# MLP weights and first scatter tables issued ahead of attention's last stores, table sum ahead of the second layer's low halves

### What is the reference?

```python
xn = layernorm(x)
# MLP: edge attributes are summed per destination token, divided by their count
summed = segment_sum(edge_attr, dst, 6250)            # 106250 edges x 64
count = segment_sum(ones, dst, 6250)
agg = summed / maximum(count, 1.0)
h = relu(concat([xn, agg]) @ W1 + b1)                 # (512 + 64) -> 1024
gnn = xn + h @ W2 + b2                                # 1024 -> 512
# attention: q, k, v per head; sums over all tokens give factors per token;
# then heads are mixed within each token, and W_out is applied
mix = attention(xn, W_qkv, b_qkv, W_out, b_out)
x = x + gnn + mix
# expert: one of 16 is chosen from the mean token
x = x + gate * (layernorm(x) @ We[idx] + be[idx])
```

### What was edited?

On SyncE, `preload` is called within the loop over attention's blocks, at the last block and ahead of the store of the last full block, and it also waits for the edge sums and issues the six tables of block 0. On VectorE the sum of block 0's tables and the division stand ahead of the wait for attention's stores; of the second layer's low halves one follows that wait, and the other comes behind the low half of the turned mean.

```diff
@@ attend, sp_program, loop over the blocks
+            if b + 1 == NB:
+                me.preload(sp)
             if b:
                 store(b - 1)
...
-        me.preload(sp)
         store(NB - 1)
@@ gnn
     def preload(sp):
         sp.wait_ge(before.mixed, FULL * before.STEPS)
         weights.load(sp)
+        edges.all_summed(sp)
+        load_tables(sp, 0, BT)
@@ gnn, sp_program (load_tables itself is moved out, unchanged)
-        edges.all_summed(sp)
-        load_tables(0, BT)
         before.over(sp)
         sp.dma_start(b1[:, :], c.b1).then_inc(b1_in, 16)
@@ gnn, dve_program
         dve.wait_ge(before.mixed, FULL * before.STEPS)
         weights.split_lo(dve, 0, 2)
-        before.over(dve)
-        weights.split_lo(dve, 2, 4)
         add_tables(0, BT)
         divide_sums(0, BT)
+        before.over(dve)
+        weights.split_lo(dve, 2, 3)
         split_agg(0, 0, BT)
+        weights.split_lo(dve, 3, 4)
         dve.wait_ge(b1_in, 16)
         add_pre(0, 0, BT, 0)
```

More of the change, by code:

```diff
@@ L1884, in gnn_stage, with load_tables @@
     WHOLE_BLOCKS = FULL * CH
+    def load_tables(sp, b, n):
+        edges.block_landed(sp, b)
+        for t in range(TABLES):
+            if n == BT:
+                sp.dma_start(agg_raw[:, t, :, :], c.table[t][bass.ds(b * BT, n), :]
+                             .rearrange("(s p) e -> p s e", p=P)).then_inc(table_in, 16)
+            else:
+                sp.dma_start(agg_raw[0:n, t, 0, :], c.table[t][bass.ds(b * BT, n), :]
+                             ).then_inc(table_in, 16)
     def preload(sp):
@@ L1944, in sp_program @@
         sp.wait_ge(agg_step, 1)
-        load_tables(1, BT)
+        load_tables(sp, 1, BT)
         sp.dma_start(c.gate_w[:, :, :], c.w_gate.rearrange("(c p) e -> p c e", p=P)).then_inc(c.gate_in, 16)
@@ L1952, in sp_program @@
         sp.wait_ge(agg_step, 5)
-        load_tables(2, BT)
+        load_tables(sp, 2, BT)
         for b in range(NB):
@@ L1964, in sp_program @@
                 sp.wait_ge(agg_step, b * 4 + 9)
-                load_tables(b + 3, sizes[b + 3])
+                load_tables(sp, b + 3, sizes[b + 3])
             if 0 < b < NB - 1:
```

### Where does the old version spend its time?

The page is one execution under the profiler, slowest core; times in us unless marked ns, Lnnn a source line. Parts: engine busy times, 40 slices in busy tenths (PEclk is TensorE's granted clock), DMA queues, the critical chain, the costliest instruction groups (busy, mean ns, idle before and its releaser), DMA issues. The chain is left out here.

```text
span 2092.2 us, 31150 instructions
## 1 busy us (share of the span) xinstructions
PE 1857.4 (89%) x10776; PEld 1497.0 (72%) x10776; DVE 1221.7 (58%) x3872; ACT 636.3 (30%) x1522; POOL 1323.1 (63%) x850
## 2 busy tenths in 40 slices
PE   2799999999999999788874898898958999997798
PEld 1688888888888888644433676777746888886686
DVE  3644453444434343177854676766758888884675
ACT  1423332223322232111112444434333434343210
POOL 4888888888888888768887877777888100000000
PEclk9999999999999999876586899998989999999899
DMA  8977888777777777799799999999979777653884
GB/s 291 229 147 149 148 160 156 151 144 153 148 163 149 139 142 129 156 256 199 141 301 213 212 198 220 218 224 198 229 157 221 235 224 222 210 172 112 302 287 153
DMA packets 501056, 400.77 MB, mean 192 GB/s; under 512 B 355604, under 2 KB 368148, under 8 KB 500900
## 3 DMA queue, kind: packets, MB, share of 16 engines
q1 hardware_dynamic: 378836, 369.73, 61.0%
q0 software_dynamic: 119952, 28.99, 21.7%
q10 hardware_dynamic: 2112, 0.07, 0.1%
HBM read 244.05 MB, written 154.62 MB: 191 GB/s over the span
## 5 line engine op out<-in xcount | busy, mean ns | idle before, releaser
L297 POOL DMA_INDIRECT table<-edge_ring,edge_row x831 | 1312.2, 1579 | 311.4 <-issue 228.1
L237 DVE SCALAR_TENSOR_TENSOR edge_sel<-edge_dst_all,edge_dst_f,upper 128x128 f32<-128x128 int16 x831 | 318.0, 439 | 93.1 <-PE edge_sum L249 75.0
L365 PE MATMUL pr_out_bank<-pr_norm_xT_hi,pr_w_hi 128*128 128x512 f32 (+1 forms) x832 | 327.6, 394 | 0.0
L365 PE MATMUL pr_out_bank<-pr_norm_xT_lo,pr_w_hi 128*128 128x512 f32 (+1 forms) x832 | 319.3, 384 | 0.0
L365 PE MATMUL pr_out_bank<-pr_norm_xT_hi,pr_w_lo 128*128 128x512 f32 (+1 forms) x832 | 318.6, 383 | 0.0
L249 PEld LDWEIGHTS edge_sum<-edge_attr,edge_sel 128*128 128x128 f32 x1662 | 230.5, 208 | 79.3 <-DVE edge_sel L237 49.7
L249 PE MATMUL edge_sum<-edge_attr,edge_sel 128*128 128x65 f32 x1662 | 236.9, 291 | 42.1 <-DVE edge_sel L237 40.8
L2343 POOL DMA_INDIRECT ex_w_raw<-in_w_exp,ex_row x4 | 5.1, 1266 | 304.2 <-issue 304.2
L365 PEld LDWEIGHTS pr_out_bank<-pr_norm_xT_lo,pr_w_hi 128*128 128x128 f32 x832 | 156.6, 188 | 32.2
L262 ACT ACTIVATE edge_ring<-edge_sum 128x260 f32<-128x260 f32 (+1 forms) x209 | 80.1, 384 | 326.6 <-PE edge_sum L249 255.8
L365 PEld LDWEIGHTS pr_out_bank<-pr_norm_xT_hi,pr_w_lo 128*128 128x128 f32 x832 | 157.0, 189 | 28.4
(11 more groups left out here) (208 smaller groups left out, 3278.2 us busy)
## 6 DMA issues: line engine op xcount, KB each, us to landing
edge_dst_all<-dst SPq DMA_DIRECT2D x103, 256.0 KB
edge_attr<-in_edge_attr SPq DMA_DIRECT2D x103, 256.0 KB
qk_halves<-pr_stage SPq DMA_DIRECT2D x48, 512.0 KB
h_pre_T<-pr_stage SPq DMA_DIRECT2D x48, 512.0 KB
gn_pre<-h_pre_T SPq DMA_DIRECT2D x48, 512.0 KB, 7.0
done<-qk_halves SPq DMA_DIRECT2D x16, 1024.0 KB
table<-edge_ring,edge_row POOLq DMA_INDIRECT x831
pr_norm_x<-in_x SPq DMA_DIRECT2D x12, 1024.0 KB
```

The source lines that it names most:

```text
L237: op = dve.scalar_tensor_tensor(out=self.sel[q][0:rows, j, 0:rows], in0=self.dst_all[k][0:rows, t:t + m * (rows - 1) + 1:m], scalar=self.d ...
L297: pool.indirect_dma_start(self.c.table[t], bass.IndirectOffsetOnAxis(ap=self.row[k][0:rows, j:j + 1], axis=0), self.sums[k][0:rows, j, :], ...
L365: mm = pe.matmul(out, a, c, start=first and i == 0, stop=last and i == n - 1)
```

### How fast was the old version?

| what | us |
|---|---|
| time, median of 3 runs | 2092.01 (2088.13 to 2098.23) |
| profiled execution: its own time | 2093.92 |
| profiled execution: span | 2092.2 |
| PE busy | 1857.4 (89%) |
| DVE busy | 1221.7 (58%) |
| ACT busy | 636.3 (30%) |
| POOL busy | 1323.1 (63%) |
| granted TensorE clock, mean | 0.932 of full speed |

### What was predicted before the run?

TensorE idles at the attention-MLP seam behind VectorE's chain. Starting the first hidden addition 13.9 us earlier, less what waiting for second tables gives back, gains 10.6 to 13.9, about 12 us: 2080 us predicted, between 2073 and 2088.

### Did it help?

New time over old: 0.9959, so close to no change.

The changed kernel took 2086.41 us (median of 15 runs, 2079.85 to 2093.95) against 2092.48 us before (15 runs beside them, 2087.64 to 2103.31). The ratio is 0.9959 with a 95% interval of 0.9946 to 0.9972. By that ratio the change is 8.6 us faster (5.9 to 11.3); the two medians differ by 6.1 us. The time lies inside the forecast range of 2073 to 2088 us, but the gain is less than the 12 us forecast.

What follows compares the result with a forecast made beforehand.

Steps and rivals of the forecast that it cites:

- The early issue: Between attention and MLP: weights can leave about 1523.4 and first tables about 1535.8, into a nearly empty DMA queue.
- The first hidden addition 13.9 us sooner: On VectorE at the seam: the MLP's first hidden addition starts near 1557.3 instead of 1571.20.
- The last store landing 3 us after its issue: At attention's end: the stores land about 3 us after issue, near 1549, instead of 13 us after.
- What is given back: Before the second sum: second tables, queued behind h_pre loads, land by 1571; VectorE wants them at 1567.7.
- the sum's own gain of 10.6 to 13.9 us: At the seam: the net gain after part is given back, between 10.6 and 13.9 us, about 12.
- the next class: Whole kernel's time within 0.5% of before, given a chance of 0.38.
- The way to slower: Six table issues take 12.43 us ahead of the stores, which land at 1562; time 2095 us; slower had chance 0.05.

### Why was the prediction right in direction and its gain too large?

**What made the kernel faster.** Before, 2.5 MB of weights were issued just ahead of attention's last store, and VectorE, which waited for that store, resumed 13.8 us after attention's last addition. From the store's issue that is 13.0 us, of which 7.4 remained in the changed kernel. With weights and tables (the six scatter tables whose sum the MLP needs) issued ahead of the stores, VectorE passed that wait after 8.2 us with the sum of the tables and the division already done, its first addition for the MLP's hidden layer came 12.8 us sooner, and the seam (from attention's last addition to the third sum of tables, both on VectorE) fell from 49.4 to 41.2 us: 8.2 us, which the time shows as 8.6 (ratio 0.9959, 0.9946 to 0.9972). Both halves of the move count: with the weights ahead of the stores but the tables put back behind them the seam was 45.6 us. VectorE's new order (the sum ahead of the wait) works only on top of SyncE's: alone it left the time where it was (0.9996) and made the seam 1.5 us longer, while SyncE's part alone (loads ahead of the stores) made it 5.7 us shorter.

**The early issue: right.** The forecast let the weights leave after the last full block's mixing and the tables after the last scatter rows, into a nearly empty queue, without holding up the stores. In the 1.3 us before the first table issue the hardware queue moved 6 packets. The six table issues took 3.13 us instead of 12.43, and the 1 MB store of the last full block went out at 1548.70, 0.03 us after the addition that it stores had ended.

**The first hidden addition 13.9 us sooner: nearly.** It came 12.8 us sooner. Of the missing 1.1 us, 0.77 is a wait for the last store, which the forecast had landed by then.

**The last store landing 3 us after its issue: the step that failed.** The forecast gave no row for its 3 us, and it took 7.4 us. The cause is the store's shape, 106 rows in one DMA. Between issue and landing its packets made 11.8 us of engine time at 1.6 of 16 engines on average, and nothing else was in the hardware queue. Issued as 96 and 10 rows it was seen after 2.8 us, at 4.7 engines, and nothing else in the kernel had changed. The Trainium skill, in DMA: Bandwidth & Descriptors, section "Why a DMA increments its semaphore by 16 and not by 1", says that a DMA runs on the largest number of engines up to 16 that divides the slowest dimension of both its sides, and that each engine's last descriptor is a write to the semaphore. The trace agrees in its packet counts: 108 hardware packets for the whole store, as 106 rows and two engines would make, and 132 for the split one, as 96 rows on sixteen engines and 10 on ten would (96 + 16 + 10 + 10). An estimate from that rule and the 11.8 us is 5.9 us on two engines.

**What is given back: right in kind, too small.** The forecast had the tables of the second block land at most 21.5 us after SyncE's first load of `h_pre` (the MLP's first product of the node features), with 0 to 3.3 us of wait, and took 1.9 us for its sum. They were summed 19.8 us after that issue, but the issue itself, which follows the stores, came at 8.6 us after attention's last addition where the forecast had 4.7. Between the first hidden addition and the second sum, 4.4 us of the 12.8 were lost. 3.3 of them are the wait for the second tables; most of the rest is two idle spells of VectorE ahead of hidden additions, 0.20 us of which the trace gives no releaser and 0.65 us in which it waited for TensorE, whose hidden matmuls took 0.63 us there and 0.40 once the clock was back. With the last store split the wait fell to 0.3 us, the seam gained 12.8 us over before, and the median time was 2078.08 us (0.9939): close to the 12 us of the forecast, once its 3 us for the store were true, though 1.0 us of its lead over the changed kernel's trace is a clock that was back sooner. With the second tables issued ahead of the loads of the residual (`base`) instead, the wait vanished too and the seam was 38.2 us.

**The chances.** The time fell inside the forecast range because the range is 15 us wide; the sum's own gain of 10.6 to 13.9 us was missed. Most weight (0.57) lay on faster by over 0.5%; the measured 0.41% lies in the next class, with an interval of 0.28% to 0.54%. The way to slower, table issues of 12.43 us ahead of the stores, did not come about: with the weights gone from the queue the issues took 3.13 us, and 7.09 us where the tables were put back behind the stores.

### What carries over to other kernels?

When a stage waits for stores, look at what SyncE issues ahead of the last one, and move loads that do not need the wait in front of the work that makes the stores. Then look at the row count of that last store: here a tail block of 106 rows took 7.4 us to land where 96 and 10 rows took 2.8. An engine that gets ahead also reaches its next load sooner: ask when that load can be issued, here only after the same wait, and what stands ahead of it in the queue.

### What did the runs show of the hardware?

SyncE's issues took longer with work ahead of them in the queue, but not by the bytes alone. The same six tables of 130 KB took 3.13 us to issue into a nearly empty queue, 6.19 us just behind 2 MB of `h_pre` loads (second tables ahead of the base loads), 7.09 us behind nothing but the 212 KB tail store of 106 rows (tables put back), and 12.43 us behind weights and stores (before).

A shorter gap on TensorE did not keep its clock here. Ahead of the turn of the mean it waited 22.5 us before and 7.6 us after. In both it came back at a granted clock of 0.50 (1.2 GHz), in the windows 1567 to 1570 before and 1561 to 1564 after. In the profiled execution after the change it stayed there longer, as these windows show (columns: window, length, then busy time of PE, PEld, DVE, ACT and POOL, granted clock, DMA share, GB/s), of the kernel after and then of the kernel before, each from about the first hidden matmul on:

```profile
1564.00:1567.00 3.00, 1.89 (x5) 1.53 (x6) 2.94 (x3) 0.00 (x0) 2.69 (x2) 0.50 0.99 343
1567.00:1570.00 3.00, 2.58 (x6) 1.16 (x5) 2.93 (x5) 1.26 (x2) 2.70 (x2) 0.50 1.07 363
1570.00:1573.00 3.00, 3.00 (x8) 2.33 (x8) 2.80 (x6) 1.26 (x2) 2.48 (x2) 0.50 1.10 367
1573.00:1576.00 3.00, 3.00 (x12) 2.39 (x12) 2.35 (x4) 1.26 (x2) 2.60 (x2) 0.84 1.11 355
```

```profile
1570.00:1573.00 3.00, 3.00 (x8) 2.23 (x8) 1.79 (x3) 0.95 (x2) 2.39 (x3) 0.55 1.14 346
1573.00:1576.00 3.00, 2.75 (x13) 1.80 (x11) 3.00 (x6) 1.57 (x3) 2.69 (x2) 1.00 1.21 296
```

Before, the hidden matmuls began at 1569.81 and the clock was back in the second window. After, they began at 1565.11 and the matmul that started at 1573.21, eight microseconds later, still took the 0.63 us of the lower clock; VectorE's 0.65 us wait for TensorE, which ended at 1574.22, comes at the end of that stretch. The length of the gap does not explain it: with VectorE's order alone changed the gap was 21.7 us, and the matmuls were faster only 9.3 us after the first hidden one. The slow return goes with VectorE's new order in four of its five traces (8.1 to 9.3 us, against 3.0 and 4.3 in the two traces of the old order), but with the last store split it took 3.7 us. The cause is open.
